# Final norm's scale, shift and the output bias folded into the projection weights of a sequence block

## What was changed

The last norm's scale and shift and the output bias are worked into `Wout` once. The kernel builds a 128 x 128 matrix `fold_L` on VectorE and multiplies the transposed `Wout` by it on TensorE, with a second matmul of one row that adds `bout`. ScalarE and VectorE then split the product into high and low parts. The final norm's output now has only the constant 1 added, and the bias additions and the loading of 128 rows of `bout` are gone. One row of `bout` is loaded at slot -3.

```diff
+    FOLD_AT = -1
...
         for i, what in enumerate(PREP.get(n, [])):
             take((PAIR0, PAIR1, FF0, FF1, FF0, FF1)[i], ("prep",) + what)
+        if n == FOLD_AT:
+            take(FF0, ("fold", 0))
+            take(FF1, ("fold", 1))
...
-        SPLIT = [q for n in sorted(PREP) for q in PREP[n] if q[0] in ("W1", "Wout")]
+        SPLIT = [q for n in sorted(PREP) for q in PREP[n] if q[0] == "W1"]
...
@@ sync
+                if n == 1 - AHEAD:
+                    for i in range(2):
+                        b, k = TURN["prep", "Win", i]
+                        sp.wait_ge(filled[b], k + 1)
+                    sp.dma_start(bout_row, bout.rearrange("(a v) -> a v", a=1)).then_inc(bout_loaded, 16)
...
-                if n == 2 * (LAYERS - 1):
-                    sp.wait_ge(table_step, TABLE_STEPS * (LEVELS - SHARED_LEVELS) * (LAYERS - 1))
-                    sp.dma_start(bout_rows[:, :], bout.rearrange("(a v) -> a v", a=1).to_broadcast([P, V])).then_inc(bout_loaded, 16)
@@ gpsimd
+            nc.gpsimd.memset(one_row[:, :], 1.0 / P).then_inc(ident_zeroed, 1)
...
-            def bias(mid):
-                if mid is not None:
-                    if mid == 0:
-                        pool.wait_ge(bout_loaded, 16)
-                    pool.wait_ge(xr_loaded[mid % 4], 16 * (mid // 4 + 1))
-                    nc.gpsimd.tensor_tensor(xr[:, mid % 4, :], xr[:, mid % 4, :], bout_rows[:, :],
-                                            ALU.add).then_inc(xr_biased, 1)
...
-                bias(middle_of(n + 1))
@@ scalar
-                       "Wout": lambda i: Wout_hi[:, i * HALF:(i + 1) * HALF]}
+                       "Wout": lambda i: WoutT[:, i * HALF:(i + 1) * HALF]}
...
+            def fold_out(u):
+                b, k = TURN["fold", u]
+                act.wait_ge(filled[b], k + 1)
+                nc.scalar.activation(Wout_hi[:, u * HALF:(u + 1) * HALF], bank[b][:, :],
+                                     ACT.Copy).then_inc(fold_hi_ready, 1)
...
-                    nc.scalar.activation(yn[:, :], bank[b][:, :], ACT.Identity, bias=col("lnl_b"),
-                                         scale=col("lnl_w")).then_inc(fin_hi_ready, 1)
+                    nc.scalar.activation(yn[:, :], bank[b][:, :], ACT.Identity, bias=1.0).then_inc(fin_hi_ready, 1)
...
                 for i in range(len(PREP.get(n, []))):
                     prep_out(i, n)
+                if n == FOLD_AT:
+                    for u in range(2):
+                        fold_out(u)
@@ vector
+            def find_fold():
+                b, k = TURN["params", 1]
+                dve.wait_ge(drained[b], k + 1)
+                dve.wait_ge(ident_ready, 1)
+                vv.tensor_scalar(fold_L[:, :], ident[:, :], -1.0 / P, col("lnl_w"), ALU.add,
+                                 ALU.mult).then_inc(fold_step, 1)
+                vv.tensor_scalar(fold_b[:, :], col("lnl_b"), 1.0 / P, None, ALU.mult).then_inc(fold_step, 1)
+                dve.wait_ge(fold_step, 2)
+                vv.tensor_scalar(fold_L[:, :], fold_L[:, :], fold_b[:, :], None, ALU.add).then_inc(fold_ready, 1)
+
+            def fold_lo():
+                for u in range(2):
+                    b, k = TURN["fold", u]
+                    cols = slice(u * HALF, (u + 1) * HALF)
+                    dve.wait_ge(fold_hi_ready, u + 1)
+                    vv.tensor_tensor(Wout_lo[:, cols], bank[b][:, :], Wout_hi[:, cols].bitcast(fp32),
+                                     ALU.subtract).then_inc(drained[b], 1)
...
                 if n == -1:
-                    prep_lo(-2)
+                    find_fold()
...
                 if mid is not None:
-                    dve.wait_ge(xr_biased, mid + 1)
+                    dve.wait_ge(xr_loaded[mid % 4], 16 * (mid // 4 + 1))
...
                     vv.tensor_scalar(minus_8_scales[:, :], par[:, PAR["scales"]:PAR["scales"] + OT], -8.0, None,
                                      ALU.mult).then_inc(tables_shared, 1)
+                    fold_lo()
@@ tensor
+            def fold():
+                pe.wait_ge(fold_ready, 1)
+                pe.wait_ge(bout_loaded, 16)
+                for u in range(2):
+                    drained_of("prep", "Wout", u)
+                for u in range(2):
+                    cols = slice(u * HALF, (u + 1) * HALF)
+                    ps, full = claim("fold", u)
+                    mm(ps[:, :], fold_L[:, :], WoutT[:, cols], start=True, stop=False)
+                    mm(ps[:, :], one_row[:, :], bout_row[:, cols], start=False, stop=True).then_inc(full, 1)
...
                 prep(n)
+                if n == FOLD_AT:
+                    fold()
                 if bk is not None:
                     big(bk, 1, KH, K)
```

More of the change, by code:

```diff
@@ L194, in sequence_block @@
         par = sb("par", [P, NPAR])
-        bout_rows = sb("bout_rows", [P, V])
+        spare = sb("spare", [P, V])
+        fold_L = sb("fold_L", [P, P])
+        fold_b = sb("fold_b", [P, 1])
+        one_row = sb("one_row", [1, P])
         WinT = sb("WinT", [P, K, P])
@@ L255, in sequence_block @@
         Win_nat = z[:, :, :].rearrange("p a t -> p (a t)")
+        WoutT = h[:, :, :].rearrange("p a t -> p (a t)")
+        bout_row = z[0:1, :, :].rearrange("p a t -> p (a t)")
         Wout_nat = normed[:, :, :, :].rearrange("p a r d -> p (a r) d")
@@ L299, in sequence_block @@
         xhat_ready = [sem(f"xhat_ready{i}") for i in range(2)]
-        xr_biased = sem("xr_biased")
+        fold_ready, fold_step, fold_hi_ready = sem("fold_ready"), sem("fold_step"), sem("fold_hi_ready")
         x_hi_ready = sem("x_hi_ready")
@@ L308, in front_buffer @@
                 return [xr[:, 0, :], xr[:, 1, :], xr[:, 2, :], xr[:, 3, :], xin[:, 0, :], xin[:, 1, :],
-                        ff[:, :, :].rearrange("p a t -> p (a t)"), bout_rows[:, :]][t]
+                        ff[:, :, :].rearrange("p a t -> p (a t)"), spare[:, :]][t]
             return xin[:, t % 2, :]
@@ L417, in _ @@
             nc.gpsimd.memset(two[:, :], 2.0).then_inc(ident_zeroed, 1)
-            pool.wait_ge(ident_zeroed, 3)
+            nc.gpsimd.memset(one_row[:, :], 1.0 / P).then_inc(ident_zeroed, 1)
+            pool.wait_ge(ident_zeroed, 4)
             nc.gpsimd.affine_select(out=ident[:, :], in_=ident[:, :], compare_op=ALU.not_equal, fill=1.0, base=0,
@@ L501, in double_table @@
                 n = 1 << lev
-                parts = [bout_rows[:, i * HALF:i * HALF + 2 * n].rearrange("p (c j) -> p c j", c=2) for i in range(2)]
+                parts = [spare[:, i * HALF:i * HALF + 2 * n].rearrange("p (c j) -> p c j", c=2) for i in range(2)]
                 for i in range(2):
@@ L750, in _ @@
                         act.wait_ge(filled[bw], kw + 1)
-                    nc.scalar.activation(fin_hi[:, g % BATCH, :], bank[b][:, :], ACT.Identity, bias=col("lnl_b"),
-                                         scale=col("lnl_w")).then_inc(drained[b], 1)
+                    nc.scalar.activation(fin_hi[:, g % BATCH, :], bank[b][:, :], ACT.Identity,
+                                         bias=1.0).then_inc(drained[b], 1)
                 for i in range(len(PREP.get(n, []))):
                     prep_out(i, n)
+                if n == FOLD_AT:
+                    for u in range(2):
+                        fold_out(u)
         @block.vector
@@ L891, in prep_lo @@
                         dve.wait_ge(prep_hi_ready, SPLIT.index((what, i)) + 1)
[L892 to L895, removed]
+                        vv.tensor_tensor(W1_lo[:, i, :], bank[b][:, :], W1_hi[:, i, :].bitcast(fp32),
+                                         ALU.subtract).then_inc(drained[b], 1)
[14 more added lines that the diff above has]
+                    vv.tensor_tensor(Wout_lo[:, cols], bank[b][:, :], Wout_hi[:, cols].bitcast(fp32),
+                                     ALU.subtract).then_inc(drained[b], 1)
             def add_mlp(c):
```

## The program it belongs to

```python
def attn_block(x, ...):                       # x is already layer-normed, without scale and shift
    h = x @ Win.T + bin                       # 1024 -> 128
    for l in range(4):
        y = silu(layernorm(h, ln1_w[l], ln1_b[l]))
        h = h + sconv(y, phz[l], lc[l]) * sc_lin[l]      # a complex recurrence over the tokens
        y = layernorm(h, ln2_w[l], ln2_b[l])
        h = h + silu(y @ W1[l].T + b1[l]) @ W2[l].T + b2[l]
    h = layernorm(h, lnl_w, lnl_b)            # (h - mean) * rstd * lnl_w + lnl_b
    return h @ Wout.T + bout                  # 128 -> 1024

x = x + attn_block(_layernorm(x), ...)
w = (nibbles(base_packed) - 8) * scales + w_ortho        # 1024 x 1024
out = x + _layernorm(x) @ w.T
```

## Baseline

| | |
|---|---|
| time, median of 3 runs | 920.46 us (919.26 to 920.56) |
| the profiled execution's own time | 924.39 us |
| its span | 922.6 us |
| TensorE busy | 842.0 us (91%), 3826 matmuls and transposes |
| VectorE busy | 605.2 us (66%) |
| ScalarE busy | 439.3 us (48%) |
| GpSimd busy | 359.9 us (39%) |
| GpSimd bias additions (L438) | 32, 76.4 us in all, 2388 ns each |
| mean granted clock of TensorE | 0.963 of full speed |

### One profiled run, no edit

How to read it: one execution, slowest core, us unless ns; L and a number is a source line. 1 busy time by engine, 2 the same in 40 slices (tenths; PEclk the granted TensorE clock), 3 DMA queues, 4 the chain that set the end, 5 groups by cost and what they waited for, 6 DMA issues and landing times.

```text
span 922.6 us, 11595 instructions
## 1 busy us (share of the span) xinstructions
PE 842.0 (91%) x3826; PEld 637.8 (69%) x3826; DVE 605.2 (66%) x1257; ACT 439.3 (48%) x777; POOL 359.9 (39%) x534
## 2 busy tenths in 40 slices
PE   4777777777899999999999999999999999999998
PEld 4565454555577777787777777777777777788886
DVE  6757788777867676778767675756666666334442
ACT  4655665566745454546455555545444443322111
POOL 4546667655534343434434343422222222222210
PEclk9779797888999999999999999999999999999999
DMA  7222121121102111112112111111111111121211
GB/s 275 92 69 80 57 81 58 57 90 60 45 23 73 66 69 69 68 69 70 46 69 70 69 69 46 47 46 39 50 50 47 46 46 46 47 77 61 92 69 46
DMA packets 18705, 61.07 MB, mean 66 GB/s; under 512 B 1939, under 2 KB 3030, under 8 KB 18646
## 3 DMA queue, kind: packets, MB, share of 16 engines
q1 hardware_dynamic: 18596, 60.32, 18.7%
q10 hardware_dynamic: 50, 0.01, 0.0%
HBM read 43.55 MB, written 16.78 MB: 65 GB/s over the span
## 4 chain that ended last, share of the span: by engine, by line
PE 79%; DVE 8%; ACT 8%; issue 4%; POOL 0%; DMA 0%; ACTq 0%; POOLq 0%
PE bank L1097 14%; PE bank L1099 14%; PE bank L1098 14%; PE bank L1235 9%; PE bank L1144 7%; PE bank L1091 5%; PE bank L1084 4%; PE bank L1077 4%; PE bank L1217 3%; ACT normed L577 3%; PE bank L1218 3%; PE bank L1225 2%; DVE z_last L1027 2%; DVE z L1018 1%; DVE z L1011 1%
## 5 line engine op out<-in xcount | busy, mean ns | idle before, releaser
L1097 PE MATMUL bank<-w_hi,x_hi 128*128 128x512 f32 x512 | 210.5, 411 | 1.0 <-DVE x_lo L924 1.0
L1098 PE MATMUL bank<-w_lo,x_hi 128*128 128x512 f32 x512 | 202.2, 395 | 0.0
L1099 PE MATMUL bank<-w_hi,x_lo 128*128 128x512 f32 x512 | 202.2, 395 | 0.0
L695 ACT ACTIVATE ff<-bank,par 128x512 f32<-128x512 f32 x128 | 84.4, 686 | 158.3 <-PE bank L1225 158.3
L443 POOL TENSOR_TENSOR rstd<-var,minus_half 128x4 f32<-128x4 f32 x72 | 76.9, 1068 | 204.6 <-DVE var L867 204.5
L874 DVE TENSOR_TENSOR xr<-bank,xr 128x512 f32<-128x512 f32 x128 | 86.4, 689 | 92.8 <-PE bank L1099 92.8
L426 POOL TENSOR_TENSOR rstd_w<-var_w,minus_half 128x1 f32<-128x1 f32 x64 | 48.5, 758 | 239.7 <-DVE var_w L854 238.2
L1235 PE MATMUL bank<-ff,W2T 128*128 128x512 f32 x256 | 128.8, 602 | 5.9 <-ACT ff L695 5.8
L862 DVE BATCH_NORM_STATS2 bn<-bank 128x6 f32<-128x256 f32 x144 | 54.6, 420 | 92.0 <-PE bank L1077 91.5
L1099 PEld LDWEIGHTS bank<-w_hi,x_lo 128*128 128x128 f32 x512 | 96.1, 188 | 23.7
L577 ACT ACTIVATE normed<-bank,shift,rstd 128x128 f32<-128x128 f32 x288 | 108.2, 466 | 7.1 <-POOL shift L445 7.1
(11 more groups left out here) (134 smaller groups left out, 1355.0 us busy)
## 6 DMA issues: line engine op xcount, KB each, us to landing
xr<-in_L_attn_x_dram SPq DMA_DIRECT2D x36, 512.0 KB, 4.1
out_dram<-xr SPq DMA_DIRECT2D x32, 512.0 KB, 2.9
xin<-in_L_attn_x_dram SPq DMA_DIRECT2D x26, 512.0 KB, 3.3
xr<-in_L_ffn_w_ortho_dram SPq DMA_DIRECT2D x8, 512.0 KB, 3.3
xr<-n_L_ffn_base_packed_dram SPq DMA_DIRECT2D x8, 256.0 KB, 3.6
xr<-in_L_attn_W_dram SPq DMA_DIRECT2D x1, 1024.0 KB, 5.1
z<-in_L_attn_Win_dram SPq DMA_DIRECT2D x1, 512.0 KB, 8.2
normed<-in_L_attn_Wout_dram SPq DMA_DIRECT2D x1, 512.0 KB, 6.4
```

Of the source, the lines that this page charges most:

```text
L695: nc.scalar.activation(ff[:, j % 2, :], bank[b][:, :], ACT.Silu, bias=col("b1", layer(c) * FT + j)).then_inc(drained[b], 1)
L1097: mm(ps, hi, w_h, start=first, stop=False)
L1098: mm(ps, hi, w_l, start=False, stop=False)
L1099: return mm(ps, lo, w_h, start=False, stop=last)
```

## A guess before measuring

The prediction took TensorE to set the pace in the long stretches and tile 4's late start to reach the end. From 920.5 us it added 7.1 and subtracted 0.3 for GpSimd's additions: 927.3 us, range 922.8 to 930.5 us.

## Measured

The kernel now needs 0.70% more time.

| | before | after |
|---|---|---|
| time, median (5 runs each) | 919.82 us (919.26 to 920.56) | 926.24 us (924.27 to 928.20) |
| ratio | | 1.0070, interval 1.0049 to 1.0091 |
| the profiled execution's own time | 924.39 us | 925.05 us |
| span | 922.6 us | 923.2 us |
| GpSimd busy | 359.9 us | 285.1 us |

The change makes the kernel 0.7% slower, 6.4 us by the medians. The two spans differ by only 0.6 us, since the profiled execution of the kernel before was slower than each of its five timed ones. So the traces are compared stretch by stretch here, and the cost is taken from the timed runs.

What follows compares the result with a forecast made beforehand.

Steps and rivals of the forecast that it cites:

- The delay of tile 4: At the start, tile 4's front transpose waits for VectorE to take the low part out of FF0: 7.1 us late.
- the added matmuls hide in the wait: At the start, the four added matmuls and two ScalarE copies run inside tile 4's new wait; no separate cost counted.
- The credit of 0.3 us for GpSimd's additions: Removing GpSimd's 32 bias additions, 2.4 us each, saves only about 0.3 us, since TensorE then sets the pace.
- The step that failed: In the long middle stretch TensorE, busy 256.1 of 260 us, sets the pace; the final norm's cheaper outputs got no term.

## Review

### Why the prediction was right in its main cause, and where its sum missed

The main cause of the slower time is a bank. The fold's first half sits in the PSUM bank FF0, and the next user of that bank, tile 4's front transpose, heads the chain of the start. It now waits for VectorE to take the low part out, which VectorE does only behind its table doublings, at 43.2 us. So tile 4 starts 7.24 us later and the next projection 7.9 us later. With that half alone put into a bank that is free until about 52 us, the kernel took 921.98 us, against 928.15 us for the changed kernel timed beside it. With the fold spread over gaps in which TensorE was idle anyway it took 917.98 us, against 920.35 us for the kernel before.

**The delay of tile 4, forecast as 7.1 us: right.** Tile 4's transposes started 7.24 us later, measured from the transposes of `h_in`, the result of the projection before them (1.36 us behind them before, 8.60 us after). The prediction took the time at which VectorE would reach the new operation from the old trace, 42.5 us, and added one low part of 0.65 us; VectorE came to it at 43.19 us, and `h_in` was 0.78 us late in that execution. What the prediction left out is that the delay grows behind the wait: the eight transposes took 1.94 us at a granted clock of 0.50, against 1.04 us at 1.00 before the change, and tile 5's projection was 7.9 us late.

**That the added matmuls hide in the wait: right.** They take 4.2 us, and with 1 us of short transposes in their place TensorE waited 6.20 us in place of 3.05 and the time stayed at 928.57 us. This holds only with the old bank. Once the bank was free, tile 4 was still 4.1 us later than before the change, which is the matmuls themselves.

**The credit of 0.3 us for GpSimd's additions: nothing was found there.** With only the 32 additions and the load of the bias taken away, the ratio to the kernel before was 1.0008 (0.9989 to 1.0026). They were 76.4 us of busy time, and the steady part without them is unchanged (670.4 us against 670.3).

**The step that failed: the prediction gave the final norm's new form no term. It reckoned that TensorE, busy for 256.1 of 260 us, leaves nothing to gain in the steady part.** The final norm's two ScalarE outputs fell from 0.78 to 0.59 us each when a constant replaced the two columns of scale and shift. They stand ahead of the MLP's norm, for which TensorE does wait in slots with a final stage: the trace has that wait four times, 0.22 us each. Two such slots became 0.36 and 0.38 us shorter, about what two outputs at 0.18 us less give; the trace shows only the 0.22 us as a wait. The steady part became 1.9 us shorter (670.3 to 668.4 us from first to last back matmul). With this constant alone in the kernel before, the time was 0.24% lower (0.07 to 0.42%), 2.2 us, and the steady part 1.4 us shorter. The Trainium skill, page ScalarE: Activation LUTs, section What ACT_TABLE_LOAD costs, puts about 93 ns on each per-partition pointer operand of an activation; for two that makes an estimate of 186 ns, and the trace has 780 - 598 = 182 ns.

**The sum.** With the terms as the traces have them it is 7.9 - 1.9 = +6.0 us, or +5.3 us if tile 4's 7.24 us is taken. Measured were +0.49 to +0.91%, 4.5 to 8.4 us, which holds both. The forecast had +6.8 us: the missing gain and the missing growth of the delay partly cancel. That its 927.3 us comes so close, 1.1 us above the median of the first five runs and 0.9 us below the 928.15 us of six further runs, is partly luck.

**What stays open.** Taking the 3.1 us wait away, by the other bank, saved 6.2 us of median. The shorter transposes behind it explain 0.85 us more. For the rest the record points at TensorE's clock. Over 42 to 52 us the mean granted clock was 0.54 and 0.52 in two traces of the changed kernel and 0.83 in the trace without the wait. The tile 5 projection took 6.07 us in one of those two and 6.09 us in the trace with short transposes, at a mean clock of 0.60, but 3.69 us at 1.00 in the other one and in the trace without the wait; a trace of the kernel before has 6.74. The six repeated runs of the changed kernel all had a mean clock of 0.959 to 0.964. Of the twelve runs without the wait, four had 0.959 to 0.963 and took 925.1 us (median), 3.0 us less than the changed kernel, about the wait itself; the eight others had 0.966 to 0.973 and took 921.0 us. So the surplus goes with a higher clock in two thirds of the runs. That the wait itself is what lowers the clock was not isolated.

### What to carry to other kernels

Where banks are handed on in a fixed order, new work in a bank lengthens the wait of that bank's next user, up to the last engine that drains it; ask which engine that is and what stands ahead of it in its own order. An engine at 98% busy still waits somewhere, and each of its rare waits can be shortened by cheaper work on another engine, while much larger work off the path (here 76 us) is worth nothing. One-time preparation belongs into gaps that the trace shows, each piece with the drain that frees its bank placed just behind it.

### What the runs showed of the hardware that was not expected

With two pieces of the fold (2.1 us) in a gap of 2.29 us, the sixteen projection matmuls behind that gap took 3.69 us, against 5.38 us for the same sixteen in all seven traces that left the gap idle. The granted clock shows why. Here are 30 to 32 us, in the middle of these matmuls, for the kernel before and for the kernel with the filled gap; the granted clock is the third number from the end:

```profile
30.00:32.00 2.00, 2.00 (x7) 1.53 (x6) 1.93 (x5) 0.00 (x0) 1.67 (x10) 0.50 0.42 164
```

```profile
30.00:32.00 2.00, 2.00 (x11) 1.68 (x9) 1.19 (x5) 0.12 (x1) 1.69 (x11) 1.00 0.39 145
```

Behind the idle gap the clock fell to 0.50 while the matmuls ran; with the gap filled it stayed at 1.00. The Trainium skill, page TensorE: Matmul & The Clock Gate, section What's actually happening, says that the throttled state is the default and that activity releases it, which agrees with the 3.69 against 5.38 us. The 1.7 us won here were not worth anything in that kernel: the next stage waited for GpSimd's `shift`, ready at 38.0 us, against 37.8 before, and the projection after it started at 43.96 us, against 43.74 before.

The same program also differs from run to run: that next projection took 6.74, 6.26 and 5.18 us in the traces of the kernel before, of the one without the bias additions and of the one with only the constant, and over 29 runs of the kernel before the time went from 916.67 to 923.84 us.

One ScalarE activation of 128 x 512 out of PSUM took 0.78 us with scale and shift from columns, and 0.60 us with a constant.
